# Five of 391 edge groups picked row by row by SyncE and fetched by one plain GpSimd transfer each

### What does this kernel compute?

```python
xn = _layernorm(x)
# graph attention
xp = (xn @ W).reshape(n, 4, 64)
e = leaky_relu(a_src[src] + a_dst[dst], 0.2)
e_exp = exp(e - segment_max(e, dst)[dst])
alpha = e_exp / segment_sum(e_exp, dst)[dst]
gat = relu(segment_sum(alpha[:, :, None] * xp[src], dst))
# mix
q, k, v = split(xn @ W_qkv + b_qkv, 3)     # q, k centred, squared, normalised
kv = einsum('bnc,bnd->bcd', k2, v)
mix = (v + einsum('bnc,bcd->bnd', q2, kv) / sqrt(N)) @ W_out + b_out
x = x + gat + mix
# experts: two layers with batch norm and relu, weighted sum of 8
x = x + ffn(_layernorm(x))
```

### What does the change do?

The sources of five groups (72, 136, 200, 264, 328) are also loaded to row 1 of a small on-chip tile, 128 at a time. SyncE reads one index after another into a register and copies that row of the table to a new DRAM tensor, `picked`, with one DMA for each row; 22 rows are done at each of three places of a step (66 a step) until all 2560 are. GpSimd waits until the 512 rows of such a group are there and fetches them with one plain DMA. The counts that GpSimd, SyncE and ScalarE wait for are lowered, since such a group adds 16 to its semaphore and not 64. A new input `src_rows` holds the sources by group.

```diff
--- before.py
+++ after.py
@@ -46,6 +47,8 @@
 LROWS = NVT
 ROWS = max(NGP, IT * P * P // GE)
 RING, PACE = 16, 2
+PICKED = (72, 136, 200, 264, 328)
+PROWS = 66
 IDX = 9
 XB, PB = 3, 4
 NODST = 7000
@@ -75,6 +78,11 @@
     shape = list(a.shape)
     shape[axis] = n
     return a.to_broadcast(shape)
+
+
+def counted(parity, groups):
+
+    return 16 * CH * ((groups + 1 - parity) // 2) - 16 * (CH - 1) * sum(g < groups and g % 2 == parity for g in PICKED)
 
 
 def settle(eng, sem):
@@ -490,7 +498,10 @@
                     for k in range(2):
                         link(dve.tensor_scalar(slot_i[:], grp[0:1, :], 2.0 - k, None, ALU.add))
                         link(dve.tensor_scalar(slot_i[:], slot_i[:], 1, None, ALU.arith_shift_right))
-                        link(dve.tensor_scalar(K.need[k][:], slot_i[:], 1.0, 16.0 * CH, ALU.max, ALU.mult))
+                        link(dve.tensor_scalar(K.need[k][0:1, :], slot_i[:], 1.0, 16.0 * CH, ALU.max, ALU.mult))
+                    link(dve.tensor_scalar(slot_i[:], grp[0:1, :], 64.0 - PICKED[0], 0.0, ALU.add, ALU.max))
+                    link(dve.tensor_scalar(slot_i[:], slot_i[:], 6, None, ALU.arith_shift_right))
+                    link(dve.scalar_tensor_tensor(K.need[0][0:1, :], slot_i[:], -16.0 * (CH - 1), K.need[0][0:1, :], ALU.mult, ALU.add))
                     link(dve.tensor_copy(slot_i[:], grp[0:1, :]))
                     link(dve.tensor_scalar(slot_i[:], slot_i[:], RING - 1, None, ALU.bitwise_and))
                     link(dve.tensor_copy(slotf[:], slot_i[:]))
@@ -682,6 +693,9 @@
         ps_o = [m.ps(f"ps_o{i}", [P, 2 * CH * P], BF16) for i in range(2)]
         ps_y = [m.ps(f"ps_y{i}", [P, 512]) for i in range(2)]
         got = [m.sem(f"gathered{q}") for q in range(2)]
+        picked = [m.sem(f"picked{k}") for k in range(len(PICKED))]
+        picks_in = [m.sem(f"picks_in{k}") for k in range(3)]
+        picks = [K.need[0][1:2, k * P:(k + 1) * P] for k in range(3)]
         settled, settled_act = K.att["settled_a"], K.att["settled_act"]
         dl_in = m.sem("dlist_in")
         (hot_d, dbig_d, step_d, at_d, fmax_d, ft_d, tail_d, sm_d, loaded, gone_d, sv_d, mx_d, run_d,
@@ -734,6 +748,7 @@
             return (ps_y[1], ps_t)[p % 2]
 
         assert sum(map(visits_in, range(NS))) == NG + NX
+        assert all(g == PICKED[0] + 64 * k and (k + 1) * GE <= PROWS * (g // SV - 1) for k, g in enumerate(PICKED)) and PICKED[-1] + 64 >= NG
 
         def width(p):
             return min(2, NB - 2 * p)
@@ -761,7 +776,12 @@
                             pool.wait_ge(ya_d, free)
                             settle(pool, settled)
                         if not first or u >= 2:
-                            pool.wait_ge(got[u % 2], 16 * CH * ((o * OCT + u) // 2))
+                            pool.wait_ge(got[u % 2], counted(u % 2, o * OCT + u))
+                        if o * OCT + u in PICKED:
+                            k = PICKED.index(o * OCT + u)
+                            pool.wait_ge(picked[k], 16 * GE)
+                            pool.dma_start(xg[:, q * OCT + u, :, :], dr["picked"][k]).then_inc(got[u % 2], 16)
+                            continue
                         for j in range(CH):
                             c = u * CH + j
                             pool.indirect_dma_start(
@@ -770,7 +790,7 @@
                 for o in range(NGP // OCT):
                     octet(o % 2, o, o == 0)
                 for k in range(2):
-                    pool.wait_ge(got[k], 16 * CH * ((NG + 1 - k) // 2))
+                    pool.wait_ge(got[k], counted(k, NG))
                 for c in K.exp.values():
                     pool.sem_inc(c, ONE)
                 pool.sem_inc(K.exp["hidden_done"], 4)
@@ -808,14 +828,37 @@
                 def sources_in(o):
 
                     for k in range(2):
-                        sp.wait_ge(got[k], 16 * CH * (o - IDX + 1) * OCT // 2)
+                        sp.wait_ge(got[k], counted(k, (o - IDX + 1) * OCT))
                     sp.dma_start(idx[o % IDX][:], io["src"][o]).then_inc(idx_in[o % IDX], 16)
+
+                def picks_load(c):
+                    g, j = divmod(c, CH)
+                    sp.dma_start(picks[c % 3], io["src_rows"][PICKED[g]:PICKED[g] + 1, j * P:(j + 1) * P]).then_inc(picks_in[c % 3], 16)
+
+                def rows_picked():
+                    for r in range(len(PICKED) * GE):
+                        c, p = divmod(r, P)
+                        g, j = divmod(c, CH)
+                        if p == 0:
+                            sp.wait_ge(picks_in[c % 3], 16 * (c // 3) + 16)
+                            if c > 0 and c + 2 < len(PICKED) * CH:
+                                picks_load(c + 2)
+                        row = nc.values_load(picks[c % 3][:, p:p + 1], engines=[sp.engine], min_val=0, max_val=N - 1,
+                                             skip_runtime_bounds_check_because="sources are nodes")
+                        sp.dma_start(dr["picked"][g, p:p + 1, j, :], dr["table"][bass.ds(row, 1), :]).then_inc(picked[g], 16)
+                        yield
+
+                def some(rows, count):
+                    for _ in itertools.islice(rows, count):
+                        pass
 
                 def body(q, i, n):
                     if IDX <= n(1) + IDX - 6 < NGP // OCT:
                         sources_in(n(1) + IDX - 6)
+                    some(ahead, PROWS // 3)
                     if n(1) < NS - 1:
                         rows_in(*following(q, i, n))
+                    some(ahead, PROWS // 3)
                     p = pair_at(n(1))
                     if p is not None and p + 1 < KP:
                         turned_in(p + 1)
@@ -833,6 +876,10 @@
                         if b + 1 < NB:
                             block_in(b + 1)
                         mixed_out(b)
+                    some(ahead, PROWS // 3)
+                ahead = rows_picked()
+                for c in range(3):
+                    picks_load(c)
                 turned_in(0)
                 plain_in(0)
                 sp.wait_ge(dbig_d, ONE + 1)
@@ -2057,7 +2104,8 @@
         dr = {"dst": nc.dram_tensor("list_dst", [LROWS, GE], I32).ap(),
               "table": nc.dram_tensor("edge_table", [NPAD, TW], F32).ap(),
               "bq": nc.dram_tensor("bq_row", [D], F32).ap(),
-              "mix": nc.dram_tensor("mix_rows", [NPAD, MW], F32).ap()}
+              "mix": nc.dram_tensor("mix_rows", [NPAD, MW], F32).ap(),
+              "picked": nc.dram_tensor("picked_rows", [len(PICKED), P, CH, TW], F32).ap()}
 
         class K:
 
@@ -2081,7 +2129,7 @@
             K.rel, K.last = tables[:, 0, :], tables[:, 1, :]
             K.brk = tables[:, 2, :].rearrange("p (s h v) -> p s h v", h=HEADS, v=SV)
             K.blk, K.slot = ml.sb("blk", [1, NVT // 4], I32), ml.sb("slot", [1, NVT // 4], I32)
-            K.need = [ml.sb(f"need{k}", [1, NVT], I32) for k in range(2)]
+            K.need = [ml.sb(f"need{k}", [2, NVT], I32) for k in range(2)]
             K.freed = ml.sb("freed", [1, NGP // PACE], I32)
             K.wk, K.bk, K.bvw = ml.sb("wk", [P, 2, D]), ml.sb("bk", [P, D]), ml.sb("bvw", [P, D])
             K.idx = [ml.sb(f"idx{k}", [P, 32], I32) for k in range(IDX)]
...
```

More of the change, by code:

```diff
@@ L15 @@
+import itertools
 from contextlib import ExitStack
@@ L2141 @@
     given = {
-        "x": x, "xt": np.ascontiguousarray(x.reshape(NB, P, 2, P).transpose(0, 3, 2, 1)).reshape(NB, P, D), "src": np.ascontiguousarray(edges(a["src"], 0).reshape(-1)[:NGP * GE].reshape(NGP * CH // 32, 32, P).transpose(0, 2, 1)), "dst": edges(a["dst"], NODST), "cst": cst, "visits": np.arange(NVT, dtype=np.float32),
+        "x": x, "xt": np.ascontiguousarray(x.reshape(NB, P, 2, P).transpose(0, 3, 2, 1)).reshape(NB, P, D), "src": np.ascontiguousarray(edges(a["src"], 0).reshape(-1)[:NGP * GE].reshape(NGP * CH // 32, 32, P).transpose(0, 2, 1)), "dst": edges(a["dst"], NODST), "src_rows": edges(a["src"], 0), "cst": cst, "visits": np.arange(NVT, dtype=np.float32),
         "firsts": np.ascontiguousarray(a["dst"][::GE]),
```

### What does the profiler show before the change?

How to read it: one execution, slowest core, us unless ns; L and a number is a source line. 1 busy time by engine, 2 the same in 40 slices (tenths; PEclk the granted TensorE clock), 3 DMA queues, 4 the chain that set the end, 5 groups by cost and what they waited for, 6 DMA issues and landing times. The chain is left out here.

```text
span 3100.6 us, 61865 instructions
## 1 busy us (share of the span) xinstructions
PE 2725.1 (88%) x18480; PEld 2102.7 (68%) x18480; DVE 2400.3 (77%) x6523; ACT 1558.8 (50%) x4072; POOL 1492.8 (48%) x1580
## 2 busy tenths in 40 slices
PE   7787787778787899998989977778999999999999
PEld 6676676667666777777878866565666666666666
DVE  7486677767687777777777778786888888888865
ACT  3355455545455656665666655554343443434333
POOL 0777777777777777777777777750000000000000
PEclk9788788888888989899999987879999999999999
DMA  9544444444444555555555544434101101010000
GB/s 315 150 121 125 122 125 122 125 122 124 122 119 122 138 141 141 139 141 139 143 143 138 140 123 108 111 104 133 36 12 36 33 28 36 12 36 13 12 12 12
DMA packets 207760, 315.92 MB, mean 102 GB/s; under 512 B 83393, under 2 KB 141762, under 8 KB 207298
## 3 DMA queue, kind: packets, MB, share of 16 engines
q0 software_dynamic: 75360, 212.42, 26.2%
q1 hardware_dynamic: 125250, 92.39, 10.0%
q10 hardware_dynamic: 6816, 7.15, 0.7%
HBM read 279.46 MB, written 26.86 MB: 99 GB/s over the span
## 5 line engine op out<-in xcount | busy, mean ns | idle before, releaser
L767 POOL DMA_INDIRECT xg<-edge_table,idx x1564 | 1487.4, 951 | 510.6 <-issue 499.3
L1084 PE MATMUL ps_y<-y,hotw 128*128 128x260 f32 x3512 | 840.9, 399 | 49.2 <-issue 39.1
L1084 PEld LDWEIGHTS ps_y<-y,hotw 128*128 128x128 f32 x3512 | 674.6, 199 | 192.9 <-issue 58.8
L927 ACT ACTIVATE y<-xg,w 128x65 f32 x1756 | 464.3, 337 | 7.2
L1316 DVE TENSOR_TENSOR y<-xg,ps_v 128x780 f32<-128x780 f32 x439 | 416.9, 960 | 8.6
L989 ACT CAST hotw<-hot 128x512 f32<-128x512 bf16 x439 | 266.2, 621 | 228.7 <-PE ps_y L1084 228.1
L1680 PE MATMUL ps_ye<-wo,xg 128*128 128x256 f32 x1568 | 365.3, 379 | 0.6 <-DVE xg L1991 0.5
L1680 PEld LDWEIGHTS ps_ye<-wo,xg 128*128 128x128 f32 x1568 | 292.2, 190 | 98.4 <-issue 46.6
L1716 PE MATMUL ps_h<-tables,w 128*128 128x448 f32 x832 | 321.2, 539 | 0.0
L876 ACT COPY hot_t<-ps_o 128x1024 bf16<-128x1024 bf16 x220 | 213.4, 1012 | 197.5 <-PE ps_o L1012 195.6
L1783 ACT ACTIVATE tables<-tables,bnb,bns 128x448 f32<-128x448 f32 x208 | 156.5, 760 | 306.2 <-DVE tables L2002 306.2
(11 more groups left out here) (311 smaller groups left out, 3744.3 us busy)
## 6 DMA issues: line engine op xcount, KB each, us to landing
xg<-edge_table,idx POOLq DMA_INDIRECT x1564
mix_rows<-kk SPq DMA_DIRECT2D x49, 257.0 KB
xg<-mix_rows SPq DMA_DIRECT2D x7, 1799.0 KB, 8.5
xb<-in_xt SPq DMA_DIRECT2D x50, 128.0 KB
xnk<-in_x SPq DMA_DIRECT2D x50, 128.0 KB
x<-in_x SPq DMA_DIRECT2D x7, 896.0 KB, 11.2
xt<-in_xt SPq DMA_DIRECT2D x7, 896.0 KB, 13.1
xb<-in_xt SPq DMA_DIRECT2D x24, 256.0 KB
```

Source lines behind the costliest of these rows:

```text
L767: pool.indirect_dma_start(xg[:, q * OCT + u, j, :], None, dr["table"], bass.IndirectOffsetOnAxis(ap=idx[o % IDX][:, c:c + 1], axis=0)).the ...
L927: mul = act.activation(y[v % 2][:, YV, at], xg[:, bass.ds(slot[v], 1), YV, at].rearrange("p o c -> p (o c)"), ACT.Copy, scale=w[:, v * CH ...
L1084: mm = pe.matmul(ps_y[v % 2][:, 0:RW], hotw[v % 2][:, j, :], y[v % 2][:, j, :], start=(j == 0), stop=(j == CH - 1))
```

### How fast was the old version?

| | before |
|---|---|
| median of 3 runs | 3105.0 us (3100.59 to 3106.13) |
| profiled execution, its own time | 3102.44 us |
| span of its profile | 3100.6 us |
| TensorE busy | 2725.1 us (88%) |
| VectorE busy | 2400.3 us (77%) |
| ScalarE busy | 1558.8 us (50%) |
| GpSimd busy | 1492.8 us (48%) |
| gathers, first and last start | 77.5 and 2069.0 us |

### What happened to the run time?

New time over old: 2.0781, so slower.

The changed kernel took 6452.16 us (6448.4 to 6454.95, 4 runs) against 3105.57 us for the kernel before in the same comparison: a ratio of 2.0781, 95% interval 2.0745 to 2.0817. That is 3347 us more.

The account below looks back on a forecast made before the run. The prediction took GpSimd's gathers to set the pace from about 77 to 2069 us. 3105 - 19 (gathers saved) + 220 (mixing steps delayed by SyncE's picks) gave about 3305 us; it predicted 3300 us, range 3120 to 3620.

Parts of the forecast that it names:

- Step 1: GpSimd, about 77 to 2069 us: sets the pace; one plain transfer replaces four gathers, five groups save 19 us.
- Step 2: SyncE's row copies: 0.35 us an issue, 23 us for 66, plus an estimated 0.2 us a row for load and arithmetic.
- Step 3: Steps before the mixing: SyncE's waits are long enough to hold 23 to 36 us of picks.
- Step 4: Mixing steps: 66 rows between block store and next load make TensorE stall; 13 us for 17 steps, 220 us.

### Why the direction was right and the size wrong

The forecast was 3300 us with a range of 3120 to 3620; the kernel took 6452 us. The mechanism named was the right one (SyncE's row copies hold up the mix's loads that stand behind them), and the price of one row was too low by a factor of three to five.

**The cause.** SyncE has 66 rows to copy in each of 39 steps, at 1.71 us a row: 113 us in a step that had lasted about 36.5 us. Behind those rows, in program order, stand the loads of the destination lists and of the mix's node blocks, and ScalarE and TensorE wait for them. A step then lasts what SyncE needs. From list load to list load, 22 steps before the mixing took 117.2 us each (163.3 to 2740.8 us) where they had taken 37.3 us (126.2 to 946.7 us), and 16 mixing steps took 133.9 us each (to 4883.8 us) where they had taken 36.5 us (to 1531.1 us); the extra 17 us of a mixing step are times in which SyncE waits for TensorE and ScalarE between block loads and stores. That is 80 x 22 + 97 x 16, about 3310 us; the first and the last step with picks add 37 and 38 us, and the 14 steps behind them are together 40 us shorter than before. The sum is within a few us of the 3347 us measured.

Taken apart by runs, the price of a row carries it: with constant rows and no loads 0.72 us a row and 3922 us; with a run-time address from one load in 128 rows 0.84 us and 4211 us; with a load for each row 1.71 us and 6452 us. 2560 rows times 0.87 us is 2227 us, and the last two runs are 2241 us apart. With the picks left out and only GpSimd's fetches changed the kernel took 3081 us, 26 us less than before. So the loss isn't GpSimd's. Nor is it the data movement of the copies: the same 2560 copies with constant rows cost 2530 us less, and the 816 us that are left there are again SyncE's issues, 0.677 us each, which don't grow along a row of copies.

**Step 1, GpSimd paces the stage and gains 19 us: right, and near in size partly by luck.** With GpSimd's part alone the kernel gains 26 us. The plain fetch took more of GpSimd than the 1.3 us assumed: 3.05 us from gather to gather less 1.25 us for a gather is 1.8 us, which saved 15 us in all. Against that, five of the gaps that recur every 112 gathers (2.1 us longer each than the usual one) did not come, which nobody had foreseen. In the changed kernel none of this shows, since GpSimd no longer sets the pace.

**Step 2, an issue of 0.35 us and a load of 0.2 us a row: this step failed.** A row took 1.71 us, where 0.35 to 0.55 us were put into the sum. Two parts of it, each measured:

- The issue was priced by list loads of 8 rows into on-chip memory. A copy of one table row from DRAM to DRAM takes 0.677 us to issue even with a constant address. The form of the copy explains a part: with 256 floats, which divide by 16, it took 0.589 us behind another copy and 0.473 us at the start of a stretch. The Trainium skill, "DMA: Bandwidth & Descriptors", section "Why a DMA increments its semaphore by 16 and not by 1", says that such a copy goes to the largest number of DMA engines, up to 16, that divides its outer size, and that the issuing engine itself writes the missing increments of the semaphore. The traces agree with the number of pieces: 264 floats made 61480 more packets for 2560 rows than before, 24 a row, so 12 pieces read and written, and 256 floats made 32 a row. Whether the shorter issue comes from the increments, from the smaller pieces or from something else was not separated. Most of the difference to 0.295 us isn't explained: a load of one row of 128 indices into on-chip memory took SyncE 0.363 us, and a store of one row of 256 floats from on-chip memory to DRAM, which both kernels have at 60 us, took 0.336 us in the kernel before and 0.468 us in the changed one. So one row alone is not the reason; which property of the copy from DRAM to DRAM makes it dear was not tried.
- The prediction said of the load that "no row has a price" for it. The trace of before has that price: the register loads of ScalarE, GpSimd and VectorE took 0.27 to 0.31 us in it, in their own lines (ns min/median/max), though an overview does not count them as busy:

```profile
L859 ACTq TENSOR_LOAD <-slot x110: 272/278/494, 75.9 to 2061.9; - x110
...
L1189 DVEq TENSOR_LOAD <-blk x110: 299/310/553, 76.5 to 2057.0; - x110
```

Even that would have made a row only 0.65 us at the assumed issue price. And it would not have been enough: a load that stands between two issues took 0.738 us and the row 0.87 us more than without it, while with the same loads taken eight in a row the first of eight, behind a copy, took 0.782 us, the other seven 0.27 us each, and the kernel 5380 us. The Trainium skill, "Perfetto Trace Analysis", section "DMA Instruction — HWDGE (DVE, Sync)", says that the issuing sequencer is held until the descriptors are made and its own semaphore increments are done. No run here shows whether the load waits for that or for something else of the issue before it.

**Step 3, the early steps have waits enough to hide the picks: failed with step 2.** The sum gave them no cost. A step of 36.5 us, in which SyncE issues its own loads for about 3.4 us, could hide about 33 us of rows, so even the upper 36 us that the prediction allowed for them would not quite have fitted; 113 us came, and 22 steps grew by 80 us each, half of the loss. What came late there were the destination lists, which the prediction didn't follow: between 500 and 2400 us ScalarE stood 1111.6 us for them. Even at 0.72 us a row they grew: with constant rows and no loads two index loads were 51.1 us apart (537.35 to 588.48 us).

**Step 4, in a mixing step all 66 rows fall between a block's store and the next block's load, and TensorE stands for it: right.** The load came 117 us after the store, and TensorE stood 102 us for it. A mixing step is 66 rows plus about 20 us: 68.6 us with constant rows (1932.20 to 2000.75), 133.9 us in the changed kernel.

### What carries over to other kernels?

Price work that is moved to an idle engine per item and multiply before anything else: 2560 rows x 1.71 us = 4378 us of SyncE stood against 26 us of gain and a stage of 1990 us, so no placement in the steps could have held it. Price it with the instruction in the form it will have (one row, DRAM to DRAM, run-time address, a load just ahead of each issue) and look in the trace for register loads, which no busy total counts. An idle engine whose few DMAs others wait for goes on the critical path as soon as more stands ahead of them than its waits can hold, here about 33 us a step. If register loads are needed, take several in a row before the issues: eight in a row gave back 1073 us.

### What did the runs show of the hardware?

- A register load on SyncE took 0.738 us (median) between two DMA issues. In rows of eight the first, behind an issue, took 0.782 us and the other seven 0.27 us. Loads into registers whose value nothing used left no instruction in the trace.
- The issue of a one-row copy from DRAM to DRAM of 264 floats took SyncE 0.677 us with a constant address and 0.724 us (0.763 us with a load ahead of each) with a run-time one; of 256 floats 0.589 us (0.473 us for the first of a stretch); a list load of 8 rows into on-chip memory 0.295 us.
- GpSimd's stream of gathers of 128 rows, one in 1.25 us, had an extra gap of about 2.1 us once every 112 gathers (from 217.6 to 1932.4 us, 13 times). With a plain fetch of 512 rows counted as four gathers the places stayed, and the first gap behind each fetch was missing. Its cause is not known from these traces.
